# A transformer layer with attention and eight experts on eight cores: another order of attention's blocks of queries

### What is the reference?

```python
xn = layernorm(x)
# attention
q, k, v = xn @ Wq.T, xn @ Wk.T, xn @ Wv.T        # 16 heads of 64, rotary on q and k
scores = einsum('bhqd,bhkd->bhqk', q, k) * scale
scores = where(causal, -inf, scores)             # each query sees the keys up to itself
attn = softmax(scores)                           # with the maximum of each row taken off
att = einsum('bhqk,bhkd->bhqd', attn, v) @ Wo.T
# mixture of experts
gate = xn @ Wg.T                                 # softmax over the top 2 of 8
hidden = silu(xn @ W1[e].T) * (xn @ W2[e].T)
ffn = sum over e of gating[e] * (hidden @ W3[e].T)
return x + att + ffn
```

### What does the change do?

The order of the blocks changes from the seventh place on. Before, each half rose to 15 and then fell to 0. Now 0, 2 and 4 stand between 15, 14, 13 and 11, and each half ends with 7, 8, 5. The number of groups of each block, the total of 640, the start of the turned groups (88) and the rate stay. Everything that is indexed by `ORDER` follows: `GROUPS`, `TURNED`, `GROUPS_BEFORE`, `casts_by`, the scatters, and the reloads of q for the second half. `AORD`, which was built from `ORDER`, is now written out; it begins with the same eight blocks and then takes 0, 1, 2, 3, 4, 6, 7, 5 in place of 7, 1, 3, 6, 5, 4, 2, 0.

```diff
-ORDER = (1, 3, 6, 9, 12, 15, 14, 13, 11, 10, 8, 7, 5, 4, 2, 0)
+ORDER = (1, 3, 6, 9, 12, 15, 0, 14, 2, 13, 4, 11, 10, 7, 8, 5)
 NI = 2 * NB
 PREFILL = 5
...
-AORD = ORDER[3:12] + ORDER[0:3] + ORDER[12:16]
+AORD = (9, 12, 15, 14, 13, 11, 10, 8, 0, 1, 2, 3, 4, 6, 7, 5)
```

### Where does the old version spend its time?

One profiled execution on the slowest core, in us unless ns is written; L12 is line 12 of the kernel. 1 busy time (PEld: TensorE's weight loads), 2 busy tenths in 40 slices (PEclk: granted clock), 3 DMA queues, 4 the chain that ended last, 5 costly groups with the idle time before them and its releaser, 6 DMA issues.

```text
span 1996.2 us, 46133 instructions; the slowest of 8 cores (1962.2 to 1996.2 us)
## 1 busy us (share of the span) xinstructions
PE 1786.9 (90%) x18239; PEld 1311.6 (66%) x18393; DVE 1113.8 (56%) x2141; ACT 717.2 (36%) x1418; POOL 257.9 (13%) x352
## 2 busy tenths in 40 slices
PE   4899888899799868999999999999999998989972
PEld 2554435777677758988899999999994443434430
DVE  5878877998899831222222222222229776867735
ACT  2453215899789865333333333333330000000000
POOL 3001023200000001010040101010100000111114
PEclk9999989999999989999999999999999999999986
DMA  7768656566797889889988888876734879899988
GB/s 168 128 103 140 199 154 126 133 116 118 144 133 109 126 169 180 144 163 182 199 156 165 158 174 153 168 134 124 129 102 169 277 251 312 293 311 327 304 280 269
DMA packets 123599, 358.64 MB, mean 180 GB/s; under 512 B 21056, under 2 KB 44096, under 8 KB 115520
## 3 DMA queue, kind: packets, MB, share of 16 engines
q0 software_dynamic: 38512, 172.09, 49.6%
q1 hardware_dynamic: 57664, 98.64, 15.8%
q10 hardware_dynamic: 27216, 84.94, 12.4%
HBM read 428.01 MB, written 120.59 MB: 275 GB/s over the span
## 4 chain that ended last, share of the span: by engine, by line
PE 57%; DMA 23%; DVE 9%; issue 5%; ACT 2%; SPq 2%; POOL 1%; another core or an unknown queue 0%; ACTq 0%; DVEq 0%; POOLq 0%
PE pp L851 20%; PE pp L918 8%; DMA hid_d<-hst 6%; PE pp L855 6%; DMA hq<-hid_d 6%; PE pp L618 5%; PE pp L719 4%; DVE cmx L1331 4%; PE pp L922 3%; PE pp L670 3%; DMA w<-w_l 3%; DMA xg<-xnr,slots 3%; PE pp L700 2%; PE pp L828 1%; DMA out<-ya 1%
## 5 line engine op out<-in xcount | busy, mean ns | idle before, releaser
L851 PE MATMUL pp<-w,xgT 128*128 x4928 | 566.3, 271 | 9.9 <-DMA w<-w_l 9.9
L851 PEld LDWEIGHTS pp<-w,xgT 128*128 128x128 bf16 x4928 | 469.9, 98 | 52.4 <-issue 10.4
L1397 DVE TENSOR_TENSOR hid<-sil,pp 128x250 bf16<-128x250 f32 x396 | 163.7, 418 | 605.6 <-ACT sil L1065 605.6
L1331 DVE TENSOR_REDUCE cmx<-pp 128x1 f32<-128x512 f32 (+3 forms) x640 | 352.1, 604 | 57.5 <-PE pp L670 37.7
L1028 ACT ACTIVATE pt<-pp 128x512 bf16<-128x512 f32 (+3 forms) x640 | 304.9, 530 | 41.8 <-PE pp L719 23.8
L1065 ACT ACTIVATE sil<-pp 128x250 f32<-128x250 f32 x396 | 149.1, 382 | 427.7 <-PE pp L851 337.2
L1434 DVE TENSOR_TENSOR yac<-yac,pp 128x512 f32<-128x512 f32 x360 | 238.6, 686 | 69.3 <-PE pp L918 53.7
L719 PE MATMUL pp<-qa,ka 128*128 128x128 bf16 x2176 | 224.6, 220 | 15.7 <-ACT qa L1013 8.8
L918 PE MATMUL pp<-w,hq 128*128 x876 | 199.8, 381 | 33.0 <-DMA hq<-hid_d 24.9
L670 PE MATMUL pp<-ka,qa 128*128 128x512 bf16 (+3 forms) x549 | 184.3, 349 | 18.3 <-DVE cmx L1331 13.9
L719 PEld LDWEIGHTS pp<-qa,ka 128*128 128x128 bf16 x2176 | 158.1, 98 | 58.9 <-ACT qa L1013 13.8
(11 more groups left out here) (179 smaller groups left out, 1935.9 us busy)
## 6 DMA issues: line engine op xcount, KB each, us to landing
w<-w_l POOLq DMA_DIRECT2D x176, 500.0 KB, 18.0
w_b<-w_l POOLq DMA_DIRECT2D x44, 1024.0 KB, 10.0
w<-w_b ACTq DMA_DIRECT2D x41, 1024.0 KB
hq<-hid_d SPq DMA_DIRECT2D x72, 512.0 KB, 8.4
y_d<-yac ACTq DMA_DIRECT2D x18, 1024.0 KB, 19.6
hid_d<-hst SPq DMA_DIRECT2D x64, 256.0 KB, 11.8
xg<-zt SPq DMA_DIRECT2D x36, 256.0 KB, 4.5
xt<-x SPq DMA_DIRECT2D x16, 512.0 KB, 7.1
```

The costliest lines, as they stand in the source:

```text
L851: r = e.matmul(pp[:, po:po + 2 * HC], xgT[:, xo:xo + 128], w12[c % 2][k][:, bass.ds(v, 2 * HC)], start=k == 0, stop=k == KC - 1)
L1331: e.reduce_max(cm_hc[:, p % 4, h ^ 1, c:c + 1], pp[:, o:o + w], axis=AX.X).then_inc(v_mx, 1)
L1397: e.tensor_tensor(hid[n % 4][:].rearrange("p (j s) -> p j s", j=2)[:, 0:w, 0:HC], sil[n % 2][:].rearrange("p (j s) -> p j s", j=2)[:, 0:w, ...
```

### How fast was the old version?

| what | value |
|---|---|
| median of 3 runs | 1990.41 us (1984.65 to 1992.85) |
| profiled execution, its own time | 1998.08 us |
| its span, slowest core (core 6) | 1996.2 us |
| spans of the 8 cores | 1962.2 to 1996.2 us |
| mean granted TensorE clock, core 6 | 0.970 |
| PE busy over the span | 1786.9 us, 90% |
| DVE busy | 1113.8 us, 56% |
| ACT busy | 717.2 us, 36% |
| scores (L670), first to last start | 228.4 to 702.9 us |
| last division of attention (L1358) | 710.9 us |

### What did the forecast say?

GpSimd's queue of casts and the last expert weights behind it were taken to bound the experts' start, so attention ending 0 to 7 us earlier was worth 0 us: 1989 us, no change that counts, range 1979 to 2000.

### Did it help?

Run time stayed within half a per cent, up by 0.45%.

| | before | after |
|---|---|---|
| median, same series | 1992.51 us | 2003.12 us |
| ratio, after to before | | 1.0045 (95%: 1.0025 to 1.0065) |
| profiled execution, its own time | 1998.08 us | 1995.82 us |
| its span, slowest core | 1996.2 us (core 6) | 1994.0 us (core 3) |

The new order is slower by 0.45%, some 9 us, and the interval leaves no room for none. The medians are over all 14 runs of each kernel, of which three on each side ran slow, with a lower clock on one die, and are left out of the ratio. Each trace is of one execution. In the two traces the time from the first expert matmul to the end of the span, which the change doesn't touch, is 3.8 us a core shorter after than before, which is put down to chance, so the two spans side by side say nothing of the change; the traces are read for where the time lies.

The account below looks back on a forecast made before the run.

Parts of the forecast that it names:

- Mixing short and long blocks wins back part of the trough: Attention, 500 to 550 us: short blocks between long ones recover TensorE time, so attention on TensorE ends 0 to 7 us earlier.
- The prize: TensorE's 500 to 550 us window in attention lies 7.2 us below its neighbour; part of that was to be won back.
- The tail costs 3 us: End of attention, without scores next to it: groups of blocks 8 and 5 instead of 2 and 0, estimated 3 us.
- The queue, not attention, starts the experts: Attention's end: GpSimd's last cast at 717.46 us sets the experts' start; earlier end worth 0 us, later free to about 6.
- the scores to which the casts are tied are always done before the queue comes to them: GpSimd's casts in attention: in either order their score counts are reached before the queue comes to them; bytes cast unchanged.
- The strongest way to the other side: Second half's end: too few blocks have maxima, attention ends 20 us later, 14 past slack, about 2004 us; slower by over 0.5%: 0.13.

### Why was the prediction wrong?

**What happened.** The kernel became 0.45% slower (ratio 1.0045, 1.0025 to 1.0065), some 9 us, because attention ends 13.3 us later in the mean over the cores (725.7 against 712.4 us). GpSimd's queue of casts, which on three cores ended behind attention before, covers only part of that: the experts start 6.5 us later (744.4 against 737.9), on the latest core 10.5 us later (752.6 against 742.1). The prediction was 1989 us, no change, with 1979 to 2000 as the range; the median came to 2003.12.

Two measures are used here. Undisturbed time is the least time that any of the eight cores took for each short piece of attention, summed; it holds what the order costs by itself. Gaps are spells of over 1 us in which TensorE runs no matmul, from 340 us to the last maximum. Pieces are named by maxima: number 1 to 320 belong to the first half of attention, 321 to 640 to the second.

**Mixing short and long blocks wins back part of the trough, so attention ends 0 to 7 us earlier: wrong, and the step that failed.** The trough, where short blocks of both halves meet (maxima 320 to 384), went from 44.1 to 43.1 us: 1 us won. Against it stand 2.2 us lost in the first half, 3.4 us between maxima 448 and 608, and 3.9 us from there to attention's end, so that the new order costs 8.5 us in all, and 6 us of gaps came on top. With the new order in the first half alone the undisturbed time rose by 2.0 us; in the second half alone by 7.5; with only the second half's last six blocks changed it rose by 4.0 us where the order differs, 3.7 of them at the very end. So about half of the 7.5 us come from the long blocks at the end, and the rest from the short blocks between long ones ahead of it. The prize was also read too large: the 7.2 us came from one core that had a gap of 2.4 us in its trough; on the two cores without a gap there or in the window behind it, it was 5.3 and 3.8.

**Why the second half costs.** Each group of scores is done twice; the second time (a turned group, which ScalarE takes the exponentials from) it can be done only when its whole block has its maxima. Towards the end the turned groups come ever closer behind the scores: by the schedule of the new order 32 groups behind at score 512, 23 at 576 and 20 at 620, while a block of 24 groups needs 29 until its maxima are turned. By the schedule, from score 480 on, 29 scores pass without a turned group (18 before), 11 of them in a row (5 before), each run then made up for two at a time. Short blocks between long ones add to this, because they push the long ones back to where the distance is smaller: of the 29 scores 18 lie at or before score 608, where the old order has 12. What each of these spells costs in time was not measured one by one. The run of 11 near the end shows on ScalarE as an idle spell of 3.85 us, for which the kernel before had 0.80. Left for the time behind the last score are 18 groups of 53 key blocks of 128 keys, where the falling order left 15 of 29. The spell and the longer tail were there, with the same 3.85 and 10.2 us, when the last six blocks alone were changed. In the first half the distance is never under 58, and no run took apart what costs the 2.2 us there.

**The tail costs 3 us: right.** From the last maximum to attention's end it took 10.2 us in place of 7.7, so 2.5 us. What the sum left out is everything in front of the tail: 6 us of undisturbed time.

**Not in the sum at all: gaps.** TensorE's gaps rose from 7.3 to 13.4 us a core. In single executions with the new order in the first half alone they were 12.1 us, with it in the second half alone 7.9. In the traces of the two kernels and of six variants of them, eight cores each, 196 gaps between 340 and 705 us are longer than 1.5 us, and in 184 of them a 16 KB packet of the instruction queue lands within the gap; TensorE goes on 1.36 us (median) behind it. That is no chance: such a packet lands every 9 us on a core, so a gap of the mean length, 2.8 us, would hold one in about three cases of ten. Nearly half of the 184 sit at six fixed places of the program, 13 groups apart (387, 399, 412, 425, 438, 451).

So these gaps are in all likelihood waits for instructions. In one gap looked at closely, 16 packets of the casts, each of 32 KB and some 4.7 us long, held the 16 DMA engines for 94.3% of 5 us. Over all traces, the casts' queue held the engines for 96% of the 4 us ahead of the 184 packets, in the mean, and for 71% ahead of the other 2413; but half of those had over 90% ahead of them too, so the casts alone don't explain which packet comes late. The Trainium skill, "Runtime: NRT & Kernel Launch", section "Instruction fetch mechanics", says that instructions are fetched in blocks of 16 KiB by a DMA queue of the sequencer's own, at a cost that is "mostly hidden"; the packet's size here agrees, and for 184 of the 2597 packets of 16 KB in these traces the cost was not hidden. The Trainium skill, page "DMA: Bandwidth & Descriptors", section "Queues, rings and completion order", has each DMA engine serve its queues in turn, a packet at a time; a fetch that waits behind a packet of the casts would agree with that, but no run here timed the wait by itself.

Why a new first half puts 4 us of gaps at maxima 384 to 416, where the falling one has 1, is open: with the row loads moved away from there the gaps fell to 2.3 us and grew just behind. Each kernel has one trace, so how much of the 6 us is the order's and how much that execution's is open as well: the four traces with the old first half have 7.3 to 9.9 us of gaps (8.5 in the mean), the four with the new one 9.8 to 13.4 (11.8).

**The clock.** It follows the gaps. The granted clock fell from 2.4 to 1.2 GHz for spells of 3.4 to 6.8 us in attention, 6.0 us a core before and 11.9 after. 31 of these 36 falls came while TensorE stood in a gap or within 2 us of the gap's end. How much of the loss is the clock's no run took apart.

**The queue, not attention, starts the experts, so a later end costs nothing up to 6 us: right on the core read, wrong as a rule for the kernel.** I took the slack from one core, the slowest, where the last cast was issued 6.6 us, and the weights 7.1 us, behind the last division. On five of the eight cores they were issued as soon as attention's last matmuls were done, and there attention's end counted already. One of the premises failed with it, that the scores to which the casts are tied are always done before the queue comes to them: on core 3 of the changed kernel the profile shows the last cast waiting 10.43 us for a score. Over the cores the time from attention's end to the experts' start ran from 34.3 down to 19.4 us before, and with the last four casts moved out of attention it is 19.4 us on the quickest core, so one core had some 15 us of cover and one none. With these casts moved away the mean fell from 25.5 to 20.6 us: 4.9 us of cover. In the traces the cover works as said: each half of the change alone made attention 4.2 and 6.1 us longer and the experts' start only 1.5 and 1.2 us later. The kernel's times agree (1.0003 and 1.0006), but at 0.3% either way, which is 6 us, they can't show that nothing was lost. Of the 13.3 us, 4.9 went into cover and 1.9 into a shorter lead once the casts are away (18.7 against 20.6 us). The latter may be the new order of transposes in `AORD`, which no run took alone.

**The strongest way to the other side** was named with the right mechanism: too few blocks with maxima at the end of the second half, attention some 20 us later, 2004 us. That 2004 is so near the measured 2003.12 is in part luck: the order itself cost 8.5 us and not 20, and 6 us of gaps, which it didn't name, were added. It was given too small a chance because the trough was looked at as something to win, and the order's end was not worked through: the distance between scores and turned groups at each block could be had from the code before any run.

### What carries over to other kernels?

In a pipeline whose consumer needs a finished block, order the blocks so that they shrink with the distance that is left. Here long blocks last left both idle spells and a longer tail (3.9 us), and short blocks between long ones pushed the long ones to where the distance was too small (3.4 us) and won back 1 us in the trough. Slack behind another queue is read on all cores, not on the one of the page, where it was 7.1 us and on five others none; and it makes costs non-additive, so two halves of a change can each cost next to nothing at the next stage's start, and together not. To see 2 us in a kernel of 2000, take the least time over the cores of each short stretch of equal work, and make sure that one of the cores had no gap in it.

### What did the runs show of the hardware that was not expected?

TensorE stood still for 1.5 to 6 us, often at fixed places of straight-line code, and went on 1.36 us (median) behind a 16 KB packet of the instruction queue (184 of 196 gaps over 1.5 us); ahead of these packets bulk casts held the DMA engines for 96% of 4 us in the mean. And four casts of 1 MB each moved from attention into the expert stage, with the same bytes in all, made that stage 22.9 us longer (774.7 against 751.8 us), though the mean DMA share there only went from 0.79 to 0.84 on the core shown. At 750 to 950 us, where the casts ran, it went from 0.88 to 0.97: the mean over the stage did not show that there was little room where they landed. It was not the weights that came late then but the stores of the hidden values, for which ScalarE waited 79.0 us in place of 27.3 on core 3.
